# Merging the value and output weights of an attention layer, head by head, on the chip

## The edit

The product of value and output weights of each head, a 128x128 matrix, is made on the chip at the start, scaled by the norm weight, and kept as rounded hi and lo parts. Instead of values, x times these matrices is made for each job: 128 columns per head where there were 64, in two PSUM banks. The output sum then takes the transposed probabilities times these directly, one job earlier than before and ahead of the transposes of the step; the head outputs, their copy and the separate output product are gone. The normalized x overwrites x, and its transposes stand in the step in which they are used. Some buffers are shared and setup loads moved.

```diff
-                mm(ps_v[:, 0, :], xT_hi[:, tok], wv_hi[:, h, :], start=True, stop=False)
-                mm(ps_v[:, 0, :], xT_hi[:, tok], wv_lo[:, h, :], start=False, stop=False)
-                mm(ps_v[:, 0, :], xT_lo[:, tok], wv_hi[:, h, :], start=False, stop=True).then_inc(v_ready, 1)
+                for hp in range(2):
+                    hi = wz_hi[:, h, hp, :, :].rearrange("p c n -> p (c n)")
+                    lo = wz_lo[:, h, hp, :, :].rearrange("p c n -> p (c n)")
+                    mm(ps_pv[:, hp, :], xT_hi[:, tok], hi, start=True, stop=False)
+                    mm(ps_pv[:, hp, :], xT_hi[:, tok], lo, start=False, stop=False)
+                    last = mm(ps_pv[:, hp, :], xT_lo[:, tok], hi, start=False, stop=True)
+                last.then_inc(pv_ready, 1)
...
+            def transpose_x(g):
+                pe.wait_ge(xn_done, JOBS * (g + 2))
+                for t in range(TILES):
+                    last = nc.tensor.transpose(ps_pv[:, 1, P * t:P * t + P], x_in[:, t, :], ident_sb[:, :])
+                last.then_inc(xT_ready, JOBS)
...
+                p = n - 2
+                if inside(p):
...
+                    for s in range(SEGS):
+                        rows = slice(SEG * s, SEG * s + SEG)
+                        mm(ps_p[rows, 0, P * t:P * t + P], probT_pm[:, rows], pmv_out[:, h, :],
+                           start=h == 0 and t == 0, stop=False, skip_group_check=True)
+                    for c in range(CH):
+                        for s in range(SEGS):
+                            rows = slice(SEG * s, SEG * s + SEG)
+                            last = mm(ps_p[rows, 0, P * t:P * t + P], probT_seg[:, c, rows],
+                                      values[:, (u - 2) % JOBS, s, c, :], start=False, stop=h == 1 and c == CH - 1,
+                                      skip_group_check=True)
+                    last.then_inc(p_ready, 1)
...
-                p = n - 3
-                if inside(p):
...
-                    mm(dst, probT_pm[:, (u - 3) % 4, :], pmv_out[:, h, :], start=h == 0 and t == 0, stop=False,
-                       skip_group_check=True)
-                    for c in range(CH):
-                        last = mm(dst, outT[:, (u - 3) % 2, c, :], wout_sb[:, CH * h + c, :], start=False,
-                                  stop=h == 1 and c == CH - 1, skip_group_check=True)
-                    last.then_inc(p_ready, 1)
+                if u == 2 and inside(g, GROUPS) and inside(g + 1, GROUPS):
+                    transpose_x(g)
...
-                    for c in range(CH):
-                        for s in range(SEGS):
-                            for hp in range(2):
-                                rows = slice(DH * hp, DH * hp + DH)
-                                last = mm(ps_o[rows, 0, P * c + SEG * s:P * c + SEG * s + SEG],
-                                          values[rows, (u - 2) % JOBS, s, c, :],
-                                          probT_seg[rows, u % 2, c, SEG * s:SEG * s + SEG], start=True, stop=True,
-                                          skip_group_check=True)
-                    last.then_inc(o_ready, 1)
...
-                if u == 1 and inside(g + 1, GROUPS):
...
-                    for t in range(TILES):
-                        last = nc.tensor.transpose(ps_o[:, 0, P * t:P * t + P], xn[:, t, :], ident_sb[:, :])
-                    last.then_inc(xT_ready, 1)
...
+                    for h in range(2):
+                        for hp in range(2):
+                            rows = slice(DH * hp, DH * hp + DH)
+                            for c in range(CH):
+                                last = mm(wz_bank(h, hp)[:, DIM * c:DIM * c + DIM], wvt_raw[rows, CH * h + c, :],
+                                          wout_sb[rows, CH * h + c, :], start=True, stop=True, skip_group_check=True)
+                            last.then_inc(wz_ready, 1)
...
-                if inside(n - 2):
-                    act.wait_ge(o_ready, n - 1)
-                    wait(act, p_ready, n - 3)
-                    nc.scalar.copy(outT[:, u % 2, :, :].rearrange("p c q -> p (c q)"), ps_o[:, 0, :]
-                                   ).then_inc(o_copied, 1)
```

More of the change, by code:

```diff
@@ L73, in post_norm_layer @@
         wqk_lo = sb("wqk_lo", [P, 16, P], F32R)
-        wv_hi = sb("wv_hi", [P, 2, HALF * DH], F32R)
-        wv_lo = sb("wv_lo", [P, 2, HALF * DH], F32R)
-        wout_sb = sb("wout_sb", [P, 2 * CH, DIM])
+        wz_hi = sb("wz_hi", [P, 2, 2, CH, DIM], F32R)
+        wz_lo = sb("wz_lo", [P, 2, 2, CH, DIM], F32R)
         pmv_out = sb("pmv_out", [P, 2, DIM])
@@ L102, in post_norm_layer @@
         rrms = sb("rrms", [P, TILES])
-        xn = sb("xn", [P, TILES, DIM])
         xT_hi = sb("xT_hi", [P, GTOK], F32R)
@@ L110, in post_norm_layer @@
         kbd = [sb(f"kbd{h}", [P, CH, 2, TILES * SEGS, KEYS]) for h in range(2)]
-        values = sb("values", [P, JOBS, SEGS, CH, DH])
+        values = sb("values", [P, JOBS, SEGS, CH, DIM])
         wqk_raw = qT[1][:, :, :].rearrange("p a b -> p (a b)")
-        wv_raw = roped[:, 1, :, :].rearrange("p a b -> p (a b)")
+        wvt_raw = values[:, 4, :, :, :].rearrange("p s c n -> p (s c) n")
+        wv_raw = values[:, 7, :, :, :].rearrange("p s c n -> p (s c n)")
+        wz_raw = values[:, 5:7, :, :, :]
         neg_max = sb("neg_max", [P, 2, HALF])
@@ L121, in post_norm_layer @@
         prob_pm = sb("prob_pm", [P, 2, HALF, PM])
-        probT_seg = sb("probT_seg", [P, 2, CH, P])
-        probT_pm = sb("probT_pm", [P, 4, P])
-        outT = sb("outT", [P, 2, CH, P])
+        probT_seg = sb("probT_seg", [P, CH, P])
+        probT_pm = sb("probT_pm", [P, P])
         r1 = sb("r1", [P, TILES, DIM])
@@ L131, in post_norm_layer @@
         x1 = sb("x1", [P, TILES, DIM])
+        pm_raw = x1[:, :, :].rearrange("p t d -> p (t d)")
+        pmk_sb = pm_raw[:, 0:256].rearrange("p (a b c) -> p a b c", b=2, c=PM)
+        pmv_sb = pm_raw[:, 256:512].rearrange("p (a b) -> p a b", b=2 * PM)
+        bias_part = pm_raw[0:96, :].bitcast(BF16)
         x1T = sb("x1T", [P, P])
@@ L146, in post_norm_layer @@
         z = sb("z", [P, 2, PAIRS, DIM])
+        wout_sb = z[:, :, :, :].rearrange("p a b c -> p (a b) c")
         r2_x2 = sb("r2_x2", [P, 2, TILES, DIM])
@@ L149, in post_norm_layer @@
         exp_raw = r2_x2[:, :, :, :].rearrange("p a t d -> p (a t d)")
+        bias_raw = exp_raw[0:96, :]
         st2 = sb("st2", [P, TILES, 6])
@@ L155, in post_norm_layer @@
         ps_qk = psum("ps_qk", 2)
-        ps_v = psum("ps_v", 1)
+        ps_pv = psum("ps_pv", 2)
         ps_s = psum("ps_s", 2)
         ps_t = psum("ps_t", 1)
-        ps_o = psum("ps_o", 1)
         ps_p = psum("ps_p", 1)
@@ L173, in post_norm_layer @@
         w_split = sem("w_split")
-        wv_scaled = sem("wv_scaled")
-        wv_rounded = sem("wv_rounded")
-        wv_split = sem("wv_split")
+        wvt_ready = sem("wvt_ready")
+        wvt_copied = sem("wvt_copied")
+        wz_ready = sem("wz_ready")
+        wz_scaled = sem("wz_scaled")
+        wz_rounded = sem("wz_rounded")
+        wz_split = sem("wz_split")
         exp_rounded = sem("exp_rounded")
@@ L201, in post_norm_layer @@
         moved_first = sem("moved_first")
-        v_ready = sem("v_ready")
-        v_copied = sem("v_copied")
+        pv_ready = sem("pv_ready")
+        pv_copied = sem("pv_copied")
         s_ready = sem("s_ready")
@@ L252, in exp_bank, with wz_bank @@
             return ps_s if isinstance(group, int) and group == GROUPS - 1 and t % 2 else ps_qk
+        def wz_bank(h, hp):
+            return ps_pv[:, hp, :] if h == 0 else (ps_p if hp else ps_t)[:, 0, :]
         def wait(eng, s, count):
@@ L311, in residual, with projected_first, projected @@
         def residual(g, u):
-            group, t = (g, 0) if u == JOBS - 1 else (g - 1, u + 1)
+            group, t = (g, u - 6) if u in (6, 7) else (g - 1, u + 2)
             return (group, t) if t < TILES and inside(group, GROUPS) else None
+        def projected_first(g, u):
+            return [LEAD_QK - 2] if at(g, u, 0, 0) else []
+        def projected(g, u):
+            m = JOBS * g + u + LEAD_QK
+            if at(g, u, 0, 0):
+                return [LEAD_QK - 1, LEAD_QK]
+            if isinstance(g, int) and g < 0:
+                return [m - 2] if m >= 2 else []
+            return [m] if inside(m) else []
         def run(eng, step, first=2):
@@ L334, in _ @@
             sp.dma_start(wqk_raw[:, 0:QUAD], wqk[:, 0:QUAD]).then_inc(ld["wqk0"], 16)
-            sp.dma_start(wv_raw, wv).then_inc(ld["wv"], 16)
+            for h in range(2):
+                pairs = wv_raw[:, HALF * DH * h:HALF * DH * (h + 1)].rearrange("p (c s d) -> p s c d", c=CH, s=2)
+                for s in range(2):
+                    heads = slice(CH * DH * (2 * h + s), CH * DH * (2 * h + s + 1))
+                    sp.dma_start(pairs[:, s, :, :], wv[:, heads].rearrange("p (c d) -> p c d", d=DH)
+                                 ).then_inc(ld["wv"], 16)
```

(151 more changed lines are left out.)

15 lines of the change are left out of this document (4 added, 11 removed).

## The program it belongs to

```python
xn = rmsnorm(x, norm_w)
q, k, v = split(xn @ w_qkv)            # 16 heads of 64
q, k = rope(q), rope(k)
k_s = concat(pm_k, k_segment); v_s = concat(pm_v, v_segment)
attn = softmax(where(allowed, q_s @ k_s.T / 8, min))
out = (attn @ v_s) as 1024 columns @ w_out + b_out
x = layernorm(x + out)
gate = softmax(x @ gate_w + gate_b), cut at 0.1 and rescaled
x = layernorm(x + sum_e gate_e * (x @ expert_w[e] + expert_b[e]))
```

## Where the time went without the edit

| what | before |
|---|---|
| time, median of 3 runs | 621.06 us (618.87 to 621.64) |
| span of the profiled execution | 616.9 us |
| TensorE matmuls busy | 520.2 us (84%) |
| VectorE busy | 472.4 us (77%) |
| ScalarE busy | 398.7 us (65%) |
| GpSimd busy | 384.2 us (62%) |
| chain that ended last | VectorE 35%, TensorE 35%, ScalarE 15%, issue 10% |

### Profiler output for the unedited kernel

How to read it: one execution, slowest core, us unless ns; L and a number is a source line. 1 busy time by engine, 2 the same in 40 slices (tenths; PEclk the granted TensorE clock), 3 DMA queues, 4 the chain that set the end, 5 groups by cost and what they waited for, 6 DMA issues and landing times.

```text
span 616.9 us, 16214 instructions
## 1 busy us (share of the span) xinstructions
PE 520.2 (84%) x5136; PEld 409.1 (66%) x5136; DVE 472.4 (77%) x1124; ACT 398.7 (65%) x1692; POOL 384.2 (62%) x522
## 2 busy tenths in 40 slices
PE   0767998988888898988899888899888888988872
PEld 0545876876667776766677666677766676767661
DVE  5955897766898768888678678887689867865587
ACT  7378777776666668665667665666776666576620
POOL 5646677656565676765686555766667556753645
PEclk9989999999999999999999899999999999989998
DMA  6065545432434334243333324342343433230000
GB/s 198 13 119 122 108 78 103 87 62 56 99 75 95 56 57 87 55 94 72 68 64 69 85 54 94 72 86 51 61 87 61 98 72 67 43 70 25 8 14 18
DMA packets 99882, 44.72 MB, mean 72 GB/s; under 512 B 72480, under 2 KB 91552, under 8 KB 99840
## 3 DMA queue, kind: packets, MB, share of 16 engines
q1 hardware_dynamic: 99840, 44.20, 34.6%
HBM read 9.83 MB, written 2.10 MB: 19 GB/s over the span
## 4 chain that ended last, share of the span: by engine, by line
DVE 35%; PE 35%; ACT 15%; issue 10%; POOL 2%; DMA 1%; DVEq 1%; ACTq 0%; SPq 0%; POOLq 0%
DVE prod L760 8%; ACT prob L546 5%; ACT values L573 5%; DVE gsel L800 5%; DVE z L692 5%; DVE gprob L793 5%; PE ps_o L987 4%; PE ps_qk L1010 4%; PE ps_p L950 4%; PE ps_t L931 3%; PE ps_s L915 3%; DVE z L681 3%; PE ps_qk L1012 3%; PE ps_qk L1011 3%; DVE neg_max L824 2%
## 5 line engine op out<-in xcount | busy, mean ns | idle before, releaser
L546 ACT ACTIVATE prob<-ps_s,neg_max 128x80 f32<-128x80 f32 x512 | 159.8, 346 | 101.9 <-DVE neg_max L824 101.9
L760 DVE TENSOR_TENSOR prod<-ps_qk,angle 128x512 f32<-128x512 f32 x248 | 153.1, 680 | 1.6 <-issue 0.8
L468 POOL TENSOR_TENSOR prob_seg<-prob,rden 128x512 f32<-128x512 f32 x64 | 66.7, 1043 | 99.2 <-DVE rden L728 99.0
L573 ACT COPY values<-ps_v 64x256 f32<-64x256 f32 x256 | 93.7, 366 | 43.7 <-PE ps_v L869 40.2
L546 ACT ACTIVATION_READ_ACCUMULATOR prob<-ps_s,neg_max 128x1 f32 x512 | 115.7, 226 | 0.0
L455 POOL TENSOR_TENSOR roped<-prod 128x512 f32<-128x512 f32 x64 | 83.6, 1306 | 47.7 <-DVE prod L760 47.0
L1010 PE MATMUL ps_qk<-xT_hi,wqk_hi 128*128 128x512 f32 x124 | 58.6, 472 | 46.8 <-DVE z L681 32.2
L915 PE MATMUL ps_s<-kbd,qT 128*64 128x160 f32 x1024 | 86.6, 313 | 0.0
L456 POOL TENSOR_TENSOR roped<-prod 128x512 f32<-128x512 f32 x64 | 83.4, 1304 | 0.0
L915 PEld LDWEIGHTS ps_s<-kbd,qT 128*64 128x64 f32 x1024 | 67.0, 141 | 14.8 <-issue 14.2
L987 PEld LDWEIGHTS ps_o<-probT_seg,values 64*64 64x64 f32 x2048 | 64.7, 134 | 15.4 <-issue 11.2
(11 more groups left out here) (114 smaller groups left out, 1072.6 us busy)
## 6 DMA issues: line engine op xcount, KB each, us to landing
kbd<-roped SPq DMA_DIRECT2D x252, 64.0 KB, 2.1
qT<-roped SPq DMA_DIRECT2D x120, 128.0 KB, 2.4
x_in<-in_x SPq DMA_DIRECT2D x8, 256.0 KB, 3.0
x_res<-in_x SPq DMA_DIRECT2D x8, 256.0 KB, 3.4
out_dram<-r_x SPq DMA_DIRECT2D x32, 64.0 KB, 1.6
angle<-in_cos SPq DMA_DIRECT2D x16, 64.0 KB, 2.5
angle<-in_sin SPq DMA_DIRECT2D x16, 64.0 KB, 2.2
qT<-in_wqk SPq DMA_DIRECT2D x2, 256.0 KB, 5.3
```

Of the source, the lines that this page charges most:

```text
L468: pool.tensor_tensor(prob_seg[:, r, :, :], prob[:, r, :, 0:SEG], recip.to_broadcast([P, HALF, SEG]), ALU.mult)
L546: last = nc.scalar.activation(prob[:, r, i, :], score[:, i // 4, i % 4, :], ACT.Exp, bias=neg_max[:, r, i:i + 1], accum_out=den[:, r, i:i ...
L573: last = nc.scalar.copy(values[DH * hp:DH * hp + DH, (u + LEAD_QK) % JOBS, s, :, :].rearrange("p c d -> p (c d)"), ps_v[SEG * s:SEG * s + ...
L760: last = nc.vector.tensor_tensor(prod[:, r, k, :].rearrange("p (t q) -> p t q", q=P), bank[:, part, :].rearrange("p (t q) -> p t q", q=P), ...
```

## Expected

In steps without experts, TensorE's order was to delay ScalarE's exponentials and VectorE's reciprocal: 1.4 + 0.7 = 2.1 us, less 0.96 us to spare, some 1.1 us for 28 tiles, 31 us. Other terms zero: 652 us, 8 in 10 between 626 and 676.

## Measured

The kernel now needs 12.6% more time.

The changed kernel takes 698.56 us (median of 3 runs, 695.36 to 700.75) where the kernel before takes 621.06: 1.126 times as long, 95% interval 1.118 to 1.133. The profiled execution has a span of 699.0 us beside 616.9.

The account below looks back on a forecast made before the run.

Parts of the forecast that it names:

- the expert step is held by VectorE's chain and hides what moves in it: Steps with an expert tile: VectorE's chain sets their length, so work moved within them was taken to cost nothing.
- I put these together at zero: Turning x inside its step and merging weights at the start may cost microseconds, one stage less gives some back: net zero.
- 1.1 us lost per expert tile: Steps without experts: transposes to reciprocal move back 2.1 us, the logit had 0.96 us to spare; 28 tiles give 31 us.
- the turning of x that was put at nothing: Turning x around inside the step that needs it: may cost some microseconds, counted in a sum put at zero.
- The 0.7 us for three more value products: Value products go from three to six per job, starting 0.23 us apart, ahead of the scores: 0.7 us more.
- The output products ahead of the transposes: Twenty 128-column half-array products now before the transposes: about 1.4 us with the persistent-memory ones, delaying steps without experts.
- TensorE's own work falls: Per job, head products and output projection removed against products added: TensorE's work falls by a few tenths of a microsecond.

## Looking back

### Why the prediction was wrong

The direction was right and the size was not: 652 us was said with a range of 626 to 676, and 698.56 us was measured, 77.5 us more than before where 31 were forecast.

- **The main cause of the measured outcome** is that the change takes TensorE work from in front of its wait for VectorE's weighting and puts work behind it. The 1.15 us of head products that used to fill the expert step before that wait are gone; the wait grew from between 1.17 and 1.46 us to between 2.24 and 3.12 us; and behind 18 of 23 of them, against 3 of 24 before, value products ran at a granted clock of about half (0.52 over 3 us in the case shown), so that some or all of the value products, doubled by the change and standing ahead of the scores, took up to 0.63 us each in place of 0.39. With ten useless products put into the wait the clock stayed at 1.00 and the kernel took 671.9 us, 26.6 us less. With half of the value products left out besides, it took 651.5 us, another 20.5 us less. And the kernel before, with nothing changed but fifteen of those sixteen head products left out of its expert steps, went from 621.6 to 639.3 us though it did less. With the wait filled and half of the value products left out, 32 us of the span are still lost: 18.0 in the start and the first group, 11.3 in the six middle groups, 2.7 in the last one.
- **The step that failed is "the expert step is held by VectorE's chain and hides what moves in it".** VectorE does hold that step, and the last two expert steps of a group even became shorter, from 10.80 and 11.07 us to 10.09 and 9.80. But the step does not hide a longer wait: the clock that TensorE loses there is paid in the next step, 27.8 us over the six middle groups. The trace before had shown the signs, as 3 of the 24 waits were already followed by 0.63 us products.
- **"I put these together at zero" was the second miss.** That was said of merging the weights at the start, of turning x around inside the step that needs it, and of one stage less at the end. The start with the first group costs 21.2 us. The trace shows why: the first value products wait for the split merged weights and start at 30.48 us in place of 22.53, and the four value copies of a job, which ScalarE does one after the other, take 2.35 us together in place of 1.50. This part is read from the two traces and was not tried. So is the turning of x in the step that needs it: VectorE waited 4.86 us for the rounded x ahead of its maximum in one such step (0.61 us in the kernel before), and of all even steps this one stayed longest with the clock held and half of the value products left out, 9.35 us for 7.22.
- **1.1 us lost per expert tile was about right at full clock, but by luck.** With the clock held by the extra products a group of four expert tiles takes 76.9 us where it took 72.3, so 1.2 us per tile. But 3.7 of these 4.6 us lie in the first four steps, which hold the turning of x that was put at nothing; the last four lose 0.9, so about 0.5 us per tile, and expert steps there gave back 0.7 and 1.3 us that the prediction had not counted. The 0.7 us for three more value products is what leaving them out gave back in each even step (8.48 to 7.79 us). The output products ahead of the transposes, put at 1.4 us, measured 1.2 us, but are not a loss of their own: with these products put back behind the transposes the kernel took 696.8 us, as good as unchanged, since TensorE then waited 1.17 us for ScalarE, whose value copies had grown by 0.85 us. The prediction had put nothing in its sum for the longer copies.
- That TensorE's own work falls was true by count (3,960 instructions for 5,136) and holds at full clock: with ten useless products in each of 24 waits it was busy for 559.8 us, and without their 60 us (an estimate, 2.50 us for ten) that leaves 500, against 520.2 before. In the changed kernel itself the busy time rose by 17 us, with a part of the products at half clock.

### What to carry to other kernels

Before work is taken out of an engine's stream, see what wait it stands in front of: here the work that filled a wait was free, and taking it away cost more than it saved, as TensorE's clock dropped behind the longer wait. When work moves, ask on which side of the step's longest wait it ends up, and read the durations of one unchanged instruction right after that wait, before and after. And where a path is held back by two engines side by side, as here by TensorE's products and ScalarE's copies, undoing the one alone can give nothing: 696.8 us for 698.6.

### What the runs showed of the hardware

A kernel got slower by doing less: 621.6 to 639.3 us without fifteen of the sixteen head products in front of the wait, at a granted clock of 0.94 over the steady part in place of 0.99; and a kernel got faster by doing more, 698.6 to 671.9 us with ten useless products in the wait, at 1.00 in place of 0.92. "TensorE: Matmul & The Clock Gate" in the Trainium skill (section "Part 1: The HAM clock gate") says that the throttled state is the default and that activity releases it; the traces agree with their 0.52 after a wait of 2.31 us and 1.00 over the steady part with the wait filled. The fall does not follow each wait: after waits of 2.24 to 2.39 us of the changed kernel the value products came at 0.39 us in three cases and at about 0.6 us in five, and in the kernel before without those head products 5 of 24 waits, 1.98 to 2.08 us long, were followed by value products at 0.39 us.
